# Decoder of two post-norm layers on eight cores: more clock-keeping matmuls around the first head products, and ScalarE's first two steps in the other order

### What is the reference?

```python
q = jnp.einsum('ntc,hdc->nhtd', x_q, w_q)      # 16 heads of 64
k = jnp.einsum('ntc,hdc->nhtd', x_q, w_k)
v = jnp.einsum('ntc,hdc->nhtd', x_q, w_v)
a = jnp.einsum('nhtd,nhsd->nhts', q, k) / math.sqrt(q.shape[3])
a = jnp.where(causal_forbidden[None, None], -jnp.inf, a)
a = jax.nn.softmax(a, axis=3)
y = jnp.einsum('nhts,nhsd->nthd', a, v).reshape(a.shape[0], t, -1)
return y @ w_o
```

### Which lines change?

Three edits, all in the first attention's beginning. The fillers ahead of the weights go from 13 to 20. Ten fillers of the same kind are put between the head products and the wait for the tokens. ScalarE takes the high part of the first group of heads (MH of group 0) before it waits for the tokens; the second group's stays behind the tokens.

```diff
                     pe.wait_ge(still_ready, 1)
-                    keep_clock(yp[:], 13)
+                    keep_clock(yp[:], 20)
...
+                    keep_clock(yp[:], 10)
                     pe.wait_ge(xh_ready, 1)
                     pe.wait_ge(xl_ready, 1)
...
                     act.wait_ge(half_ready, 1)
                     nc.scalar.activation(warm[:], half[:, 0:1], ACT.Exp)
-                    act.wait_ge(xt0_landed, 16)
-                    nc.scalar.copy(XH[:, 0], XT[:, 0:4, :]).then_inc(xh_ready, 1)
-
...
                     m_high(0)
+
+                    act.wait_ge(xt0_landed, 16)
+                    nc.scalar.copy(XH[:, 0], XT[:, 0:4, :]).then_inc(xh_ready, 1)
                     m_high(1)
```

### Where does the old version spend its time?

The page is one execution under the profiler, slowest core; times in us unless marked ns, Lnnn a source line. Parts: engine busy times, 40 slices in busy tenths (PEclk is TensorE's granted clock), DMA queues, the critical chain, the costliest instruction groups (busy, mean ns, idle before and its releaser), DMA issues. The chain is left out here.

```text
span 521.1 us, 10402 instructions; the slowest of 8 cores (511.7 to 521.1 us)
## 1 busy us (share of the span) xinstructions
PE 448.7 (86%) x2501; PEld 358.2 (69%) x2501; DVE 383.1 (74%) x1904; ACT 383.1 (74%) x1412; POOL 179.1 (34%) x291
## 2 busy tenths in 40 slices
PE   5989999999999999988456978798767498998995
PEld 2767888888888888858245767686755257385894
DVE  1699888899989998947676878787855954353765
ACT  2699999999999999957566666776653665482762
POOL 0135334433443333424444364454434075000000
PEclk9899999999999999999757766777565599596999
DMA  7680000000000000003581223123000000000000
GB/s 227 182 242 2 1 1 1 2 1 1 1 2 0 3 1 1 1 1 88 146 293 47 62 78 92 47 63 117 1 3 0 2 0 2 1 1 0 2 1 11
DMA packets 11444, 22.49 MB, mean 43 GB/s; under 512 B 2524, under 2 KB 7448, under 8 KB 10872
## 3 DMA queue, kind: packets, MB, share of 16 engines
q1 hardware_dynamic: 11240, 21.30, 13.7%
q10 hardware_dynamic: 144, 0.52, 0.4%
HBM read 19.79 MB, written 0.19 MB: 38 GB/s over the span
## 5 line engine op out<-in xcount | busy, mean ns | idle before, releaser
L245 POOL TENSOR_TENSOR a_P<-a_P,a_rl 128x512 f32<-128x512 f32 x64 | 66.6, 1040 | 123.9 <-DVE a_rl L495 123.9
L404 ACT ACTIVATE a_P<-a_E,a_least 128x128 f32<-128x128 f32 x256 | 100.0, 398 | 0.0
L502 DVE CUSTOM_DVE_ANT_0 a_E<-a_sp,causal 128x128 f32<-128x128 f32 x256 | 58.0, 283 | 0.2 <-PE a_sp L146 0.2
L1048 ACT ACTIVATE rec_YC<-rec_PN 128x32 f32<-128x32 f32 x128 | 29.8, 233 | 35.2 <-DVE rec_PN L1131 18.1
L454 DVE TENSOR_TENSOR a_ZL<-a_zp,a_ZH 128x512 fp32r<-128x512 f32 x57 | 39.5, 693 | 18.1 <-ACT a_ZH L390 16.0
L404 ACT ACTIVATION_READ_ACCUMULATOR a_P<-a_E,a_least 128x1 f32 x256 | 49.8, 194 | 0.0
L809 POOL TENSOR_TENSOR rec_gt<-rec_GW,rec_YC 128x80 f32<-128x80 f32 (+2 forms) x90 | 31.3, 348 | 50.5 <-ACT rec_YC L1048 48.6
L521 DVE TENSOR_TENSOR a_PTL<-a_tp,a_PTH 128x512 fp32r<-128x512 f32 x64 | 43.6, 682 | 3.0 <-ACT a_PTH L430 2.8
L533 DVE TENSOR_TENSOR a_OL<-a_op,a_OH 128x512 fp32r<-128x512 f32 x64 | 43.6, 682 | 0.9 <-ACT a_OH L436 0.9
L436 ACT CAST a_OH<-a_op 128x512 fp32r<-128x512 f32 x64 | 37.9, 592 | 5.7 <-PE a_op L146 2.8
L430 ACT CAST a_PTH<-a_tp 128x512 fp32r<-128x512 f32 x64 | 38.0, 594 | 1.6 <-PE a_tp L339 1.6
(11 more groups left out here) (375 smaller groups left out, 1345.1 us busy)
## 6 DMA issues: line engine op xcount, KB each, us to landing
rec_GW<-gstore SPq DMA_DIRECT2D x15, 512.0 KB, 3.8
DWT<-in_dwT SPq DMA_DIRECT2D x1, 1664.0 KB, 9.5
GP<-in_gpT SPq DMA_DIRECT2D x1, 1664.0 KB, 11.1
UP<-in_upT SPq DMA_DIRECT2D x1, 1664.0 KB, 17.0
CTXT<-in_ctxT SPq DMA_DIRECT2D x1, 1024.0 KB, 10.1
rec_UT<-XTt SPq DMA_DIRECT2D x1, 1024.0 KB, 6.0
XT<-in_xT SPq DMA_DIRECT2D x1, 768.0 KB, 10.2
rec_UT<-rec_uTk SPq DMA_DIRECT2D x12, 64.0 KB
```

The lines of the kernel that those rows point to most:

```text
L245: nc.gpsimd.tensor_tensor(Pb[:, n % 3], Pb[:, n % 3], rl[:, n % 2, :].unsqueeze(2).to_broadcast([P, HU, S]), ALU.mult).then_inc(pn_ready, 1)
L404: ins = nc.scalar.activation(Pb[:, n % 3, h, :], Eb[:, n % 2, h, :], ACT.Exp, scale=-1.0, bias=least[:, n % 2, h:h + 1], accum_out=total[: ...
L502: ins = nc.vector.tensor_tensor_reduce(Eb[:, n % 2, h, :], sp[n % 2][:, h, :], nmask[:], 1.0, MOST, ALU.add, ALU.min, accum_out=least[:, n ...
```

### How long did it take before?

| What | us |
|---|---|
| median of three runs | 522.26 (521.57 to 523.5) |
| profiled execution, its own time | 522.92 |
| its span, slowest core (core 0) | 521.1 |
| spans of the eight cores | 521.1, 511.7, 517.0, 513.1, 518.2, 514.2, 513.2, 516.8 |
| TensorE busy on core 0 | 448.7 (86% of the span) |
| VectorE busy, ScalarE busy | 383.1, 383.1 (74% each) |
| GpSimd busy | 179.1 (34%) |

### Did it help?

The kernel needs nearly the same time, 0.34% less.

Over 20 runs each the changed kernel takes 521.53 us (median) against 523.26 before: a ratio of **0.9966, 95% interval 0.9951 to 0.9982**. Four of its 20 runs fell into a slower state, in which the cores of one die show a lower granted clock; all ratios, the mean spans and the times given from here on leave such runs out, and without them its median is 520.9. Beside the experiments it was measured once more: 0.9963 [0.9944, 0.9983], median 520.3. That is 0.34 to 0.37% faster; the forecast was 0.47%.

What follows compares the result with a forecast made beforehand. Core 0, the slowest, was taken as bound by its late loop start. Clock 2.46 us, seven fillers 0, swap 0: 522.92 - 2.46 - 0 - 0 = 520.46 us; the same step from the 522.26 median gives 519.8, range 518.0 to 522.1.

Steps and rivals of the forecast that it cites:

- the forecast's own case: 2.46 us gained before the first scores, end stretch as before: 519.8 us, own range 519.0 to 520.4, chance 0.52.
- the case where another core takes over: Another core becomes slowest, or the gain is partial or absent: 520.8 to 522.3 us, chance 0.22.
- Ten fillers hold the clock: Behind the head products: ten fillers keep the clock up, token products take 4.40 instead of 6.86 us, 2.46 us earlier.
- Seven fillers ahead cost nothing on the slowest core and 1.5 us where the weights are early: Ahead of the weights: 1.5 us of fillers, hidden on core 0 by late weights, full cost on core 3.
- The swap gives zero: ScalarE's MH before XH: zero on core 0, as ML waits for XL; +1.04 us for the chain on core 7.
- The forecast's 2.69 us: From the head products' end to the first token product: 0.08 + 0.52 + 2.09 us, or later if tokens are late.
- All cores reach the loop between 15.1 and 16.5 us: At the first scores: all cores arrive between about 15.1 and 16.5 us, instead of 13.9 to 18.9.
- Core 0 stays slowest: Over the whole kernel: core 0 still sets the time, with 518.6 us of span.
- The second rival: Another core takes over, or the clock falls later: 520.8 to 521.4 us; chance 0.22 together with partial or no gain.
- The end stretch keeps its length: Behind the 64-slot loop: the stretch stays as before, 287.12 us on core 0.

Runs made afterwards that it cites:

- behind20: Against the kernel before: 13 fillers ahead as before, 20 fillers behind the head products, ScalarE's order as before; ratio 1.0017 [0.9998, 1.0037].
- the delays: The changed kernel with ten or sixteen more fillers at the loop's end; ratios 0.9993 and 1.0036, mean spans 517.3 and 519.9 us.

### Why the prediction came out as it did

The direction was right and the size somewhat high: 0.47% forecast, 0.34 and 0.37% measured, inside the range. It is not inside the range of the forecast's own case (519.0 to 520.4): by the median of all 20 runs, 521.53, it lies in the case where another core takes over, and by the ratios, 520.3 to 520.5 from the same 522.26, at the edge of the first. The wide range made room for both.

*Ten fillers hold the clock: right.* It is 4.4 us from the first token product to the first scores on all eight cores, in both profiles of the changed kernel. Alone they give the whole gain.

*Seven fillers ahead cost nothing on the slowest core and 1.5 us where the weights are early: right, with a use that was missed.* Their price in the mean is 0.1 to 0.6 us. The prediction counted the shorter idle time in their favour but priced it at nothing; behind20 shows what it may prevent.

*The swap gives zero: right on late cores, and the loss on the others too.* The forecast's 2.69 us from the head products' end to the first token product is 2.61 us on core 2 (9.12 to 11.73). The swap alone cost the mean core 0.75 us.

*All cores reach the loop between 15.1 and 16.5 us: wrong for one.* Core 4 came at 18.36, since its tokens landed 2 us later than the latest of the profile before. Landing times differ from execution to execution, and one profile had given too narrow a picture. On such a core the fillers save the clock and still the start is as late as before.

*Core 0 stays slowest: wrong.* Core 0 itself ended at 518.2 and 517.7 us, with 518.6 forecast, but core 4 (522.1) and, in the second profile, core 5 (518.8) ended behind it. The forecast carried core 0's 2.46 us over to the slowest core, and that measured 1.8 to 1.9 us by the ratios. The second rival had this case.

*The end stretch keeps its length: not in general.* It kept it on core 0. On the mean of the cores the profiles have it 1.3 to 1.8 us longer, which the runs do not bear out, as said above. What is shown is that the arrival moves it, by the delays and by the clock's first fall in it, and that the prediction had no term for this. How much of the missing 0.6 us is due to it stays open. Why so many arrivals of the changed kernel fall on moments that give long ones is argued, not shown: on six of its eight cores the head products now start just when the fillers end (5.88 to 7.00 us for twenty, a time that depends on when the clock rises), so that the start is tied to the clock's changes and no longer to the DMAs.

The Trainium skill, "TensorE: Matmul & The Clock Gate", section "What's actually happening", says that the clock follows how busy the array has recently been. The stretch from the first token product to the first scores agrees, at 1.00 with the ten fillers and at 0.56 on core 7 of the kernel with twenty ahead and none behind.

### What carries over to other kernels?

Fillers belong in the gap whose far side runs slowly, and their number is bounded by the moment at which the work behind them is ready, since they stand in its way; leave slack for the low clock. Taking an operand earlier on one engine is worth nothing until the engine behind takes it earlier as well: read both orders. With eight cores and a maximum as the metric, look at all cores: this change narrowed their spread and hardly moved their mean. And before two profiles are compared, see whether each is a typical execution of its kernel: the mean span of all its runs tells.

### What was not expected of the hardware?

A delay of 1.95 us ahead of the recurrence cost the mean core 0.4 us, and 1.3 us more cost 2.6. The stretch behind it took 282.3 to 288.0 us in the profiled cores, with the same instructions; the clock there changes many times between its two levels (mean 0.74 to 0.78), and the long ones have the lower mean: at 0.74 all take more than 287 us, at 0.77 none more than 285. A saving ahead of such a stretch can vanish in it, or double.
